# Rotation side work of the expert turns: six reflections per turn in other gaps of the token tiles

## The chip, the cores and the metric

The program runs on one core of a Trainium2 chip. The metric is the device time of one execution in microseconds (us), lower is better. TensorE is the matmul engine, VectorE (DVE) and ScalarE (ACT) do elementwise work, GpSimd (POOL) too, and SyncE (SP) issues the transfers. The engines run side by side and wait for one another on semaphores.

## What is computed

Three transformer blocks and a rotation between the first and the second, on x of 4 x 512 tokens x 288 channels, with a conditioning row for each of the 4 batch entries. The first block has a mixture of four experts as its MLP. The part that matters here, cut from the reference:

```python
# first block, after its attention
hmid = gelu(einsum('tc,ech->eth', xf, w1) + b1)       # 4 experts, 288 -> 1152
eo = einsum('eth,ehc->etc', hmid, w2) + b2            # 1152 -> 288
x = x + g_mlp * einsum('te,etc->tc', cw, eo)
# rotation: needs the QR of P (288 x 64) and the exponential of a 64 x 64 skew matrix per entry
U, _ = jnp.linalg.qr(P)
v = silu(cond) @ W.T + b ; A = skew(v) ; R = expm(A)
z = x @ U ; x = x + (z @ R - z) @ U.T
```

Neither U nor R depends on x. The kernel computes both while the experts run: QR by 64 Householder reflections one after the other and then 18 small stages; the exponential by a norm, 12 terms of a series and 16 squarings.

## The kernel before

Everything is float32 here, and each float32 matmul of the program stands as two records in the trace. The first block's MLP is 16 **turns** q = 0 to 15: four experts, and in each the four batch entries b, so q = 4e + b. A turn handles 512 tokens. On TensorE (`mlp_turn`) it is this, in order:

- FC1, nine chunks m of 128 hidden columns: for m = 0 to 3 two matmuls 128x512 each (`whole_chunks`, L2179), then the four last-row products of these (`tails`, L2186), then chunk 8 with its tail, then chunks 4 to 7 and their four tails. ScalarE applies gelu to each chunk.
- FC2, four token tiles t = 0 to 3 of 128 tokens: nine matmuls 128x288 (L2212) that accumulate in one bank; two banks alternate.

VectorE adds the result of each token tile to x in three instructions (`mlp_out`, L1370, L1373, L1378). The first of them frees the bank (`f2_read`), which TensorE waits for two tiles later.

Between these pieces lie **gaps** with numbers, in which the rotation's steps are placed. In the order of TensorE's program: gaps 0, 1, 2 stand behind the chunks 0, 1, 2; gap 3 behind the tails of chunks 0 to 3; gap 4 behind chunk 8 and its tail; gaps 5, 6, 7 behind the chunks 5, 6, 7; gap 8 behind the last tails; then for tile t gap MH+TB+t = 13+t in the middle (behind the fifth of its nine matmuls) and gap MH+t = 9+t at its end (MH = 9, TB = 4). VectorE walks the same gaps in its own order: gaps 0 to 8, then for each t gap 13+t, `mlp_out` of tile t, gap 9+t. So at the end of a tile VectorE first does `mlp_out` and then the side step, and in the middle of a tile it does the side step first and `mlp_out` of the same tile behind it. The table of what lies in which gap is `rotation_work` (L80 on); both engines read it through `in_gap`.

A **reflection** j goes round three engines. TensorE makes one product (`reflection_of`, L2118, two records) when `hh_upd` says that reflection j-1 is done. VectorE copies it (L1500), forms the square of the norm (L1502), GpSimd takes the root (L776), VectorE goes on from L1523 to L1548, and the last instruction of the terms for j+1 (L1487) raises `hh_upd`. All of it is one chain: reflection j+1 can't begin on TensorE before L1487 of reflection j has ended. Widths shrink with j: the copy of reflection j is 96 x 2 x (64-j). The reflections use the bank psO; everything else of the side work uses psT, but for the QR stages, which come when the reflections are over.

The other side steps: `skew` (L1841 on TensorE, 12 matmuls; the four of a half fill one bank), `skewed` (L1695 on VectorE, reads that bank; skew 4, the first of the second half, waits for it), `norm` in three parts (VectorE L1669 on, and two tiny products on TensorE), `series` (L2240 on TensorE, 8 matmuls, then L1700 on VectorE), `square` (L2247, then L1708 and L1710). Series product 0 waits for the end of norm part 2. After turn 11 VectorE also runs `center_weights(False)` (L1236, L1237, three times each), and only then comes to turn 12.

The loads of the expert weights are issued by SyncE when the turns of the expert before have ended; the eight loads of skew weights follow the skew products.

Of the kernel before, what the change touches and what calls it, by code (L numbers as in the profile page):

```python
# [23 lines left out]
TB = N // P  # L24
# [10 lines left out]
MH = HID // P  # L35
# [20 lines left out]
HH_TURN = 6  # L56
# [25 lines left out]
def rotation_work():  # L82

    gaps = {}

    def work(q, gap, what, i):
        gaps.setdefault((q, gap), []).append((what, i))

    for j in range(D):
        work(2 + j // HH_TURN, (1, 4, 7, MH, MH + TB + 2, MH + 3)[j % HH_TURN], "reflection", j)  # L90
    for i in range(8):
        work(2 + i // 2, (3, 6)[i % 2], "skew", i)
    work(4, 2, "skewed", 0)
    work(6, 2, "skewed", 1)
    for i, (q, gap) in enumerate(((7, 2), (7, 5), (8, 2))):
        work(q, gap, "norm", i)
    for i in range(TAYLOR):
        work(8 + i // 3, (3, 6, MH + 1)[i % 3], "series", i)
    for i in range(SQUARINGS):
        q, k = (12, i) if i < 4 else (13 + (i - 4) // 6, (i - 4) % 6)  # L100
        work(q, ((3, 6, MH + 1, MH + 2) if q == 12 else (1, 3, 5, 7, MH, MH + 1))[k], "square", i)
    work(12, MH + 3, "qr", 0)
    for i in range(1, QR_STAGES):
        work(13 + (i - 1) // 8, (0, 2, 4, 6, 8, 9, 10, 11)[(i - 1) % 8], "qr", i)
    for i, gap in enumerate((2, 6)):
        work(15, gap, "mods", i)
    return gaps


GAPS = rotation_work()  # L110


# [2308 lines left out]
```

## Time and profile before

| | |
|---|---|
| median of 3 runs | 2247.36 us (2247.03 to 2248.31) |
| profiled execution, its time | 2245.96 us |
| profiled execution, its span | 2244.2 us |
| TensorE busy | 91% of the span |
| VectorE, ScalarE, GpSimd busy | 51%, 31%, 13% |
| mean granted TensorE clock | 0.963 |
| turns 2 to 12, which hold the reflections | about 486 to 959 us from the span's start |

Times in the rows are microseconds from the start of the span. "Idle before <-X" in a timeline is the time in which the engine had nothing to do before the instruction, and what ended it. The granted clock of TensorE has two levels, 1.0 for 2.4 GHz and 0.5 for 1.2 GHz; a number between them is the mean of a stretch.

### The profile page before, as it was taken

To read this page: it belongs to the slowest core of one execution; us is meant where nothing else is said; L and a number is where in the kernel's file an instruction comes from. 1 tells how busy PE (TensorE), PEld (TensorE's weight loads), DVE (VectorE), ACT (ScalarE), POOL (GpSimd) and SP (SyncE) were. 2 spreads that over 40 slices of the span, in tenths; PEclk is the share of its full clock that TensorE was granted. 3 is DMA by queue.
4 is the path that set the end of the run, shared out by engine and by line. 5 is a ranking of instruction groups with operands and counts; after the bars stand their busy time and mean duration, and the time that the engine had idled before them with its cause. 6 is when DMAs were issued, how large, how long until landed. Compare 5 with 4: busy or idle time off the path is not lost.

```text
span 2244.2 us, 27224 instructions
## 1 busy us (share of the span) xinstructions
PE 2035.7 (91%) x9816; PEld 1000.5 (45%) x9816; DVE 1139.3 (51%) x3338; ACT 706.8 (31%) x1244; POOL 302.2 (13%) x385
## 2 busy tenths in 40 slices
PE   6889999999999999999966978788999899999999
PEld 2223343555555555665543323233555323333555
DVE  2666665226656665643236565565212576675201
ACT  1354555121011011101111444556121255556220
POOL 2112111100000000000032223211101022121100
PEclk9899999999999999999987999999999899999999
DMA  6244341301200100100012333331202035241000
GB/s 200 74 120 129 101 117 37 118 22 33 73 3 1 51 1 1 37 6 1 0 56 65 98 105 99 100 102 38 79 29 83 3 127 154 84 126 52 21 11 21
DMA packets 139108, 144.60 MB, mean 64 GB/s; under 512 B 22895, under 2 KB 125395, under 8 KB 137823
## 3 DMA queue, kind: packets, MB, share of 16 engines
q1 hardware_dynamic: 138255, 142.28, 21.5%
q8 instruction: 78, 1.28, 0.2%
q10 hardware_dynamic: 720, 0.59, 0.1%
q14 instruction: 55, 0.45, 0.1%
HBM read 96.43 MB, written 45.31 MB: 63 GB/s over the span
## 4 chain that ended last, share of the span: by engine, by line
PE 73%; DVE 9%; DMA 6%; issue 6%; ACT 2%; POOL 2%; SPq 1%; DVEq 0%; ACTq 0%; POOLq 0%
PE ps L2212 19%; PE ps L2179 16%; PE ps L1985 6%; PE ps L1961 5%; PE ps L1970 5%; PE ps L1995 4%; DVE mx L1141 4%; PE ps L2186 3%; PE ps L1903 3%; PE ps L1877 2%; DMA arena<-q_parts 2%; DMA q_parts<-arena 2%; DMA arena<-arena 2%; PE ps L1907 1%; PE ps L1855 1%
## 5 line engine op out<-in xcount | busy, mean ns | idle before, releaser
L1141 DVE TENSOR_REDUCE mx<-ps 128x1 f32<-128x512 f32 x768 | 502.9, 683 | 301.4 <-PE ps L1961 298.6
L984 ACT ACTIVATE arena<-ps 128x512 f32<-128x512 f32 x768 | 430.8, 600 | 457.1 <-PE ps L1970 454.6
L1961 PE MATMUL ps<-arena 108*128 108x512 bf16 x768 | 307.9, 404 | 58.5 <-DVE mx L1141 39.8
L1970 PE MATMUL ps<-arena 111*128 111x512 bf16 x768 | 297.7, 393 | 29.5 <-DMA arena<-arena 14.7
L2212 PE MATMUL ps<-w_a,arena 128*128 128x288 f32 x1152 | 287.0, 408 | 0.2 <-PE ps L1855 0.2
L2179 PE MATMUL ps<-h2T,w_a 128*128 128x512 f32 x576 | 267.4, 606 | 2.8 <-issue 2.3
L2212 PEld LDWEIGHTS ps<-w_a,arena 128*128 128x128 f32 x1152 | 216.4, 190 | 67.0 <-issue 9.5
L1985 PE MATMUL ps<-arena 128*32 128x512 f32 x1536 | 212.8, 627 | 2.1 <-ACT arena L984 2.1
L1054 ACT ACTIVATE arena<-ps,w_a 128x512 f32<-128x512 f32 x144 | 88.4, 688 | 373.1 <-PE ps L2186 373.0
L1970 PEld LDWEIGHTS ps<-arena 111*128 111x128 bf16 x768 | 74.5, 99 | 245.3 <-ACT arena L984 117.3
L1961 PEld LDWEIGHTS ps<-arena 108*128 108x128 bf16 x768 | 75.5, 99 | 207.3 <-DVE mx L1141 154.1
L2179 PEld LDWEIGHTS ps<-h2T,w_a 128*128 128x128 f32 x576 | 105.5, 191 | 124.6 <-issue 117.3
L2212 PE MATMUL ps<-arena 128*128 128x288 f32 x576 | 145.7, 410 | 0.0
L1054 ACT ACTIVATE arena<-ps,arena 128x512 f32<-128x512 f32 x72 | 44.2, 688 | 306.0 <-PE ps L2186 306.0
L2179 PE MATMUL ps<-h2T,arena 128*128 128x512 f32 x288 | 139.7, 624 | 0.0
L1370 DVE TENSOR_TENSOR tmp<-ps,w_a 128x288 f32<-128x288 f32 x64 | 29.1, 455 | 206.1 <-PE ps L2212 206.1
L2212 PEld LDWEIGHTS ps<-arena 128*128 128x128 f32 x576 | 107.4, 190 | 33.2 <-issue 5.0
L793 POOL TENSOR_TENSOR arena<-arena 128x512 f32<-128x512 f32 x48 | 60.9, 1269 | 400.3 <-DMA arena<-inverse_sums 400.3
L1903 PE MATMUL ps<-w_qkv,hT 128*128 128x288 f32 x320 | 100.5, 447 | 15.5 <-DVE arena L1132 9.3
L1995 PE MATMUL ps<-w_proj,arena 128*128 128x288 f32 x384 | 102.1, 409 | 1.6 <-DVE arena L1120 0.8
L776 POOL TENSOR_TENSOR hh<-hh,half 96x1 f32<-96x1 f32 x64 | 34.4, 537 | 478.4 <-DVE hh L1502 478.4
L1903 PEld LDWEIGHTS ps<-w_qkv,hT 128*128 128x128 f32 x320 | 63.5, 207 | 52.0 <-issue 14.6
(215 smaller groups left out, 1914.2 us busy)
## 6 DMA issues: line engine op xcount, KB each, us to landing
arena<-k_parts SPq DMA_DIRECT2D x48, 432.0 KB
arena<-q_parts SPq DMA_DIRECT2D x48, 432.0 KB
arena<-inverse_sums SPq DMA_DIRECT2D x48, 256.0 KB
q_parts<-arena SPq DMA_DIRECT2D x24, 384.0 KB, 2.9
k_parts<-arena SPq DMA_DIRECT2D x24, 384.0 KB, 3.5
q_parts<-arena SPq DMA_DIRECT2D x24, 256.0 KB, 3.8
k_parts<-arena SPq DMA_DIRECT2D x24, 256.0 KB, 3.6
arena<-in_w_skew SPq DMA_DIRECT2D x8, 576.0 KB, 4.5
```

The source lines that it names most:

```text
L793: nc.gpsimd.tensor_tensor(oT[i % OS], oT[i % OS], rb[i % 2], ALU.mult).then_inc(o_ready, 1)
L984: nc.scalar.activation(pT[:, step % 2, j * N:(j + 1) * N], ps[:, k % 3, :], ACT.Exp, scale=SCALE).then_inc(exp_done, 1)
L1054: nc.scalar.activation(hid[:, m, :], hid_bank(m), ACT.Gelu_apprx_tanh, bias=b1[:, m:m + 1]).then_inc(hid_ready.sem, 1)
L1141: v.tensor_reduce(m[:, t * G + j:t * G + j + 1], psM[:, k % 2, :], AX_X, ALU.max).then_inc(max_done, 1)
L1903: mmul(bank[:, 0:C], hT[:, k, tile * P:(tile + 1) * P], w_qkv[:, k, col:col + C], start=(k == 0), stop=False)
L1961: mmul(psM[:, k % 2, :], qT[n % RING][0:KM, j, t * P:(t + 1) * P], kT[n % RING][0:KM, j, :], start=True, stop=True).then_inc(max_mm, 1)
L1970: mmul(ps[:, k % 3, :], kT[n % RING][0:KS, j, kb * P:(kb + 1) * P], qT[n % RING][0:KS, j, :], start=True, stop=True).then_inc(s_mm, 1)
L1985: last = mmul(sums[HP * j:HP * (j + 1), :], vals[u % 2][:, kb, HP * h:HP * (h + 1)], pT[:, i % 2, j * N:(j + 1) * N], start=(kb == 0), sto ...
L1995: last = mmul(bank[:, 0:C], o[:, t * P:(t + 1) * P], w_proj[:, g, :], start=(g == 0), stop=(g == NG - 1))
L2179: mmul(hid_bank(m), w1[:, c * HID + m * P:c * HID + (m + 1) * P], h2T[:, c, bass.ds(b * N, N)], start=(c == 0), stop=False)
L2186: mmul(hid_bank(m), w1[r:r + RS, o:o + P], h2T[r:r + RS, 2, bass.ds(b * N, N)], start=False, stop=True).then_inc(f1_mm.sem, 1)
L2212: last = mmul(psM[:, (t + 1) % 2, 0:C], hid[:, m, t * P:(t + 1) * P], w2[:, m, :], start=(k == 0), stop=(k == MH - 1))
```

## The change

Only the table changes. In each of the turns 2 to 12 the six reflections stand in the gaps 0, 3, 6 of FC1, in the middle of tile 0 (13), at the end of tile 1 (10) and in the middle of tile 3 (16). Before, they stood in gaps 1, 4, 7, at the end of tile 0 (9), in the middle of tile 2 (15) and at the end of tile 3 (12). The skew products go from gaps 3 and 6 to 1 and 4, the norm parts each one gap ahead, series products from 3, 6 and the end of tile 1 to 4, 7 and the end of tile 2, and the four squarings of turn 12 from 3, 6, 10, 11 to 1, 4, 7, 11. The two `skewed` steps keep their gap 2. No instruction is added, removed or resized, and turns 13 to 15 keep their table.

```diff
-        work(2 + j // HH_TURN, (1, 4, 7, MH, MH + TB + 2, MH + 3)[j % HH_TURN], "reflection", j)
+        work(2 + j // HH_TURN, (0, 3, 6, MH + TB, MH + 1, MH + TB + 3)[j % HH_TURN], "reflection", j)
     for i in range(8):
-        work(2 + i // 2, (3, 6)[i % 2], "skew", i)
+        work(2 + i // 2, (1, 4)[i % 2], "skew", i)
     work(4, 2, "skewed", 0)
     work(6, 2, "skewed", 1)
-    for i, (q, gap) in enumerate(((7, 2), (7, 5), (8, 2))):
+    for i, (q, gap) in enumerate(((7, 1), (7, 4), (8, 1))):
         work(q, gap, "norm", i)
     for i in range(TAYLOR):
-        work(8 + i // 3, (3, 6, MH + 1)[i % 3], "series", i)
+        work(8 + i // 3, (4, 7, MH + 2)[i % 3], "series", i)
     for i in range(SQUARINGS):
         q, k = (12, i) if i < 4 else (13 + (i - 4) // 6, (i - 4) % 6)
-        work(q, ((3, 6, MH + 1, MH + 2) if q == 12 else (1, 3, 5, 7, MH, MH + 1))[k], "square", i)
+        work(q, ((1, 4, 7, MH + 2) if q == 12 else (1, 3, 5, 7, MH, MH + 1))[k], "square", i)
```

**TensorE, from the last tiles of turn 3 into turn 4.** The copy width names the reflection: 53 is reflection 11, 52 is reflection 12. Before:

```order
L2118 MATMUL ps<-b_qk,one 96x2x53
L2179 MATMUL ps<-h2T,arena 128x512 x4
L2118 MATMUL ps<-b_qk,one 96x2x52
L2179 MATMUL ps<-h2T,arena 128x512 x4
L2186 MATMUL ps<-h2T,arena 128x512 x4
L1841 MATMUL ps<-arena,silu_wide 32x128 x12
```

Now:

```order
L2118 MATMUL ps<-b_qk,one 96x2x53
L2212 MATMUL ps<-w_a,arena 128x288 x4
L2179 MATMUL ps<-h2T,arena 128x512 x2
L2118 MATMUL ps<-b_qk,one 96x2x52
L2179 MATMUL ps<-h2T,arena 128x512 x2
L1841 MATMUL ps<-arena,silu_wide 32x128 x12
L2179 MATMUL ps<-h2T,arena 128x512 x4
L2186 MATMUL ps<-h2T,arena 128x512 x4
```

Between reflections 11 and 12 stood two chunks of FC1, and now stand four matmuls of FC2 and one chunk. Skew product 4 (the last row before) now comes one chunk behind reflection 12 and no longer behind three chunks and the tails.

**VectorE at the same place**, from the end of reflection 10 to the copy of reflection 11. Before:

```order
L1487 SCALAR_TENSOR_TENSOR b_qk<-b_qk 96x53
L1370 TENSOR_TENSOR tmp<-ps,w_a 128x288
L1373 SCALAR_TENSOR_TENSOR tmp<-tmp,cw,gates 128x288
L1378 TENSOR_TENSOR x<-x,tmp 128x288
L1370 TENSOR_TENSOR tmp<-ps,w_a 128x288
L1373 SCALAR_TENSOR_TENSOR tmp<-tmp,cw,gates 128x288
L1378 TENSOR_TENSOR x<-x,tmp 128x288
L1500 COPY b_qk<-ps 96x2x53
```

Now:

```order
L1487 SCALAR_TENSOR_TENSOR b_qk<-b_qk 96x53
L1370 TENSOR_TENSOR tmp<-ps,w_a 128x288
L1373 SCALAR_TENSOR_TENSOR tmp<-tmp,cw,gates 128x288
L1378 TENSOR_TENSOR x<-x,tmp 128x288
L1500 COPY b_qk<-ps 96x2x53
```

The `mlp_out` of tile 3 has gone from ahead of reflection 11 to behind it.

**TensorE in FC2 of turn 4**, from the tails to the end of tile 3. Before:

```order
L2186 MATMUL ps<-h2T,arena 128x512 x4
L2212 MATMUL ps<-arena 128x288 x9
L2118 MATMUL ps<-b_qk,one 96x2x49
L2212 MATMUL ps<-arena 128x288 x14
L2118 MATMUL ps<-b_qk,one 96x2x48
L2212 MATMUL ps<-arena 128x288 x13
L2118 MATMUL ps<-b_qk,one 96x2x47
```

Now:

```order
L2186 MATMUL ps<-h2T,arena 128x512 x4
L2212 MATMUL ps<-arena 128x288 x5
L2118 MATMUL ps<-b_qk,one 96x2x49
L2212 MATMUL ps<-arena 128x288 x13
L2118 MATMUL ps<-b_qk,one 96x2x48
L2212 MATMUL ps<-arena 128x288 x14
L2118 MATMUL ps<-b_qk,one 96x2x47
L2212 MATMUL ps<-arena 128x288 x4
```

The three products have moved four or five matmuls ahead each, and two of them now split a tile.

## Rows read from the trace of the kernel before

**Rows 1.** The page: busy time of each engine.

```profile
PE 2035.7 (91%) x9816; PEld 1000.5 (45%) x9816; DVE 1139.3 (51%) x3338; ACT 706.8 (31%) x1244; POOL 302.2 (13%) x385
```

**Rows 2.** Waits from 474 to 947 us: total, times, longest.

```profile
PE ps L2118 <- DVE b_qk L1487: 18.2, 10, 2.1
PE ps L2240 <- DVE arena L1687: 1.7, 1, 1.7
```

**Rows 3.** Timeline of TensorE, turns 3 and 4: start, length, [idle before <- what ended it].

```profile
569.83 0.35 PE L2118 MATMUL ps<-b_qk,one 96*96 96x106 f32 x2
570.01 3.62 PE L2179 MATMUL ps<-h2T,arena 128*128 128x512 f32 x8
575.65 0.42 PE L2118 MATMUL ps<-b_qk,one 96*96 96x104 f32 x2 [2.02 <-DVE b_qk L1487]
575.90 3.62 PE L2179 MATMUL ps<-h2T,arena 128*128 128x512 f32 x8
579.45 1.14 PE L2186 MATMUL ps<-h2T,arena 32*128 32x512 f32 x8
581.08 0.86 PE L1841 MATMUL ps<-arena,silu_wide 96*32 96x128 f32 x24 [0.49 <-DVE arena L1695]
...
605.77 0.33 PE L2118 MATMUL ps<-b_qk,one 96*96 96x96 f32 x2
```

**Rows 4.** Timeline of VectorE, the same stretch.

```profile
570.03 0.46 DVE L1370 TENSOR_TENSOR tmp<-ps,w_a 128x288 f32<-128x288 f32 x1 [0.75 <-PE ps L2212]
...
571.45 0.26 DVE L1500 COPY b_qk<-ps 96x106 f32<-96x106 f32 x1
...
575.32 0.27 DVE L1487 SCALAR_TENSOR_TENSOR b_qk<-b_qk 96x52 f32<-96x52 f32 x1
...
580.25 0.68 DVE L1695 TENSOR_TENSOR arena<-ps,arena 128x512 f32<-128x512 f32 x1
...
609.96 0.27 DVE L1487 SCALAR_TENSOR_TENSOR b_qk<-b_qk 96x47 f32<-96x47 f32 x1
```

**Rows 5.** Windows behind three waits; last columns: granted clock, DMA share, GB/s.

```profile
532.00:535.60 3.60, 3.59 (x7) 1.68 (x8) 2.52 (x17) 0.00 (x0) 0.53 (x1) 0.64 0.02 5
575.60:579.50 3.90, 3.85 (x14) 1.66 (x14) 2.70 (x19) 0.00 (x0) 0.53 (x1) 1.00 0.00 0
...
703.00:706.40 3.40, 3.33 (x7) 1.50 (x8) 2.35 (x17) 0.00 (x0) 0.54 (x1) 0.60 0.00 0
```

**Rows 6.** Timeline of TensorE, start of turn 5, after a wait.

```profile
618.27 5.33 PE L2179 MATMUL ps<-h2T,arena 128*128 128x512 f32 x8
623.53 1.14 PE L2186 MATMUL ps<-h2T,arena 32*128 32x512 f32 x8
```

**Rows 7.** Timeline of TensorE, FC2 of turn 7 and one tile of turn 12.

```profile
732.90 0.30 PE L2118 MATMUL ps<-b_qk,one 96*96 96x60 f32 x2
733.04 6.53 PE L2212 MATMUL ps<-arena 128*128 128x288 f32 x26
739.40 0.30 PE L2118 MATMUL ps<-b_qk,one 96*96 96x58 f32 x2
...
943.30 4.61 PE L2212 MATMUL ps<-arena 128*128 128x288 f32 x18
947.85 1.14 PE L2247 MATMUL ps<-arena 64*64 64x64 f32 x16
```

**Rows 8.** Timeline of VectorE, norm part 2 in turn 8.

```profile
749.32 0.14 DVE L1677 COPY arena<-ps 64x1 f32<-64x1 f32 x1
...
751.41 0.42 DVE L1687 COPY arena<-eye 64x512 f32<-64x512 f32 x1
```

**Rows 9.** Timeline of VectorE, start of turn 12.

```profile
920.01 0.74 DVE L1236 TENSOR_REDUCE head_sum<-w_qkv 128x32 f32<-128x576 f32 x1
...
924.74 0.16 DVE L1500 COPY b_qk<-ps 96x8 f32<-96x8 f32 x1
...
928.19 0.22 DVE L1487 SCALAR_TENSOR_TENSOR b_qk<-b_qk 96x3 f32<-96x3 f32 x1
```

## The prediction

> **What bounds the kernel now.** I read the page first. TensorE is busy for 91% of the span, VectorE for 51% [rows 1]. In the expert turns the timeline of TensorE shows matmul behind matmul and no idle time but the waits below, so the turns go at TensorE's pace, and side work costs only where TensorE waits for it. Next come the waits of the stretch with the reflections. TensorE waited 18.2 us in 10 waits for L1487, the last instruction of a reflection, 1.7 us once before series product 0 [rows 2], and 0.5 us once before a skew product [rows 3]: 20.4 us in all. The timeline puts the ten waits in one place, gap 1 of a turn. From the product at the end of tile 3 to the product in gap 1 TensorE has two chunks (569.83 to 573.63), and waits until 575.65 [rows 3]. VectorE's rows say why: at the end of tile 3 it first does `mlp_out` (570.03 to 571.45) and only then reflection 11 (copy at 571.45, L1487 ends at 575.59) [rows 4]. The last thing to read is the clock: behind the wait that ended at 532 it is granted at 0.64 for 3.6 us, so mostly at 1.2 GHz; behind an equally long one, at 575.6, it stays at 1.00 [rows 5]. Windows of that kind show a fall behind four of the ten waits, the first at 532 and the last at 703, where it is 0.60 [rows 5]. Its price: two chunks take 5.26 us at the lower clock (618.27 to 623.53) [rows 6] against 3.55 at the full one (575.90 to 579.45) [rows 3], 1.7 us.
>
> **Part 1, the turn boundary.** The amount of work is the same, so only waits, the clock and seams can change. The last reflection of a turn now starts in the middle of tile 3, with `mlp_out` of tile 3 behind it, no longer ahead. A reflection whose copy isn't held up takes from its product at 605.77 [rows 3] to the end of L1487 at 610.23 [rows 4], 4.46 us, and 0.06 more until the next product starts (575.59 to 575.65): 4.52. TensorE's own work up to gap 0 is the product, 0.18 (569.83 to 570.01), four matmuls of the tile, eight records at 0.245 (6.36 us for 26 from 733.04 to 739.40) [rows 7], 1.96, and one chunk, 1.81 (3.62 for two) [rows 3]: 3.95. The wait is 0.57 where it was 1.97 (turn 5). It falls as the reflections narrow, as before: the mean of the ten was 1.82, 0.15 under this one. So I take ten waits of 0.42, 4.2 us. This rests on the copy not being late. Ahead of it on VectorE are reflection and `mlp_out` from the end of tile 1: `mlp_out` 1.5, reflection 4.1, `mlp_out` of tile 2 1.42 make 7.0, and TensorE comes to the middle of tile 3 after 28 records and a product, 7.0 as well. They meet; being late by some tenths would add those tenths in each turn.
>
> **Part 2, the other reflections.** The chain needs 4.5 to 4.8 us. TensorE's work between products: gap 0 to 3 three chunks and tails, 6.5 (tails 1.07, from 579.45 to the end of work at 580.59 [rows 3]); 3 to 6 four chunks and a tail; 6 to the middle of tile 0 one chunk, tails and ten records, 5.3 and the product 0.25; from there to the end of tile 1 26 records, 6.4; then 7.0. None waits; the tightest has 0.8 to spare. For the reflections of gap 0 and of the end of tile 1 `mlp_out` stands in front of the copy and 1.42 come on top: 6.2 against 6.5 and 7.0. The covers are thin but hold. In the middle of tile 0 the reflection now holds up `mlp_out` of tile 0, which frees the bank for tile 2: freed 4.46 + 0.46 = 4.9 after the product, needed after 26 records and two products, 6.6. Cover 1.7.
>
> **Part 3, the skew products.** Skew product 4 goes to gap 1 of turn 4, but it waits for `skewed`, which VectorE runs in gap 2, behind the reflection of gap 0. Behind the end of reflection 11 VectorE has `mlp_out` 1.42, reflection 12 4.14, L1695 0.68 and 0.15 until TensorE starts: 6.4. TensorE has 0.06, a product 0.25 and a chunk 1.81: 2.1. **A new wait of 4.2 us**, once, in place of 0.5. Queued behind it on TensorE is all of turn 4; nothing can take its place. The other seven skew products read banks long free. On SyncE's queue the skew loads and, behind them, the load of expert 2 come some microseconds sooner, with turns to spare.
>
> **Part 4, norm, series, squarings.** Norm part 2 takes 2.5 us (749.32 to 751.83) [rows 8]. Series product 0 is now in gap 4 of turn 8. VectorE needs 1.42 + 4.0 + 2.5 = 7.9 from the end of reflection 35, TensorE has four chunks, two products and tails, over 9.5: the 1.7 us are gone. In turn 12 VectorE's `center_weights` takes 4.73 (920.01 to 924.74) [rows 9] ahead of reflection 60. It was hidden: reflection 60 ended at 928.41 and its successor's product stood behind gap 4. Now from the end of reflection 59: 1.42 + 4.73 + 3.67 = 9.8 against three chunks 5.4, a squaring 1.07 [rows 7], tails 1.07 and seams 0.3, 7.8. **A second new wait, 2.0 us**, in gap 3 of turn 12.
>
> **Part 5, seams.** Two products per turn instead of one split a tile, and one instead of none stands between matmuls that would otherwise follow one another. The trace has the mid-tile product of turn 7: behind it 26 records go at 0.2446 [rows 7], the pace of the rest. Upper bound: the tile of turn 12 behind a product and ahead of a squaring, 4.55 for 18 (943.30 to 947.85), 0.15 over that pace. 21 moved products give 0 to 3.2 us; I take 1.0, since the nearest row shows none. A gain is excluded to a few tenths, because the same instructions run.
>
> **The clock.** Waits of 0.6 us are far under those of 1.9 to 2.1 behind which it fell, and it held behind the six others, of 1.55 to 2.02. One fall behind the new 4.2 us is likely, one behind the 2.0 us possible. I take one: three falls fewer, 5.1 us. A rule speaks against this term. The Trainium skill, "TensorE: Matmul & The Clock Gate", in the section "A second HAM failure mode: psum-queue depth-cycling", tells of a kernel whose TensorE idles only briefly but often between matmul groups and whose clock swings between its levels all the same. By that rule the short waits would keep their falls or gain more; by the rows they lose them. It is the second and the fourth rival below. This trace agrees with it only in part: four of ten.
>
> **The sum.** Waits 20.4 before; after 4.2 + 4.2 + 2.0 = 10.4, so -10.0. Clock -5.1. Seams +1.0. Net -14.1. Against the profiled execution, 2245.96 us for a span of 2244.2, that is 2231.9; the median of the runs stands 1.4 above it, so **2233.3 us**. Nothing of it should be given back later, since turns 13 to 15 run at TensorE's pace and attention starts when TensorE is done.
>
> **Rivals.**
> 1. The clock falls remain, four in number: -10.0 + 1.0 = -9.0, 2238.4; with the upper bound of the seams 2240.6. For it: the fall at 0.64 and the hold at 1.00 behind equal waits [rows 5] show that length alone doesn't decide.
> 2. The thin covers fail: VectorE comes late to the middle of tile 3 or to gap 3, and 0.5 to 0.9 us come back in each of ten turns, with a fall or two: 2239 to 2244.
> 3. The gain doesn't reach the end, because a later stage starts on a load that kept its time: 2247. Against it: TensorE's waits in this stretch name VectorE only [rows 2].
> 4. Slower: each short wait still brings a fall. With all twelve waits, 12 x 1.7 = 20.4 against 6.8 before is +13.6; -10.0 + 13.6 + 1.0 = +4.6, 2252.0. It decides from about ten falls on (9.0 of gain left over divided by 1.7, and the four there were). Against it: six waits of over 1.5 us had none.
>
> **How the numbers follow.** Forecast 0.66, from 2229 (no fall, no seams, -16.8, and a tenth or two less in each wait) to 2237. Rival 1 0.16, rival 2 0.09, rival 3 0.05, rival 4 0.04. From 2229 to 2241 holds the forecast, rival 1 and half of rival 2, less the tails, about 0.8. A measurement of this kernel tells 0.2% (4.5 us) from no change. Faster: forecast, rival 1 and most of rival 2, 0.90; same 0.07; slower 0.03.
>
> **What would show it.** TensorE's waits for L1487 in gap 0, 0.2 to 0.7 us each; one wait for L1695 of about 4 us near 570; one for L1487 of about 2 us near 910; none before series product 0; turn 12 ends some 14 us sooner. The clock at 1.00 at most turn starts. Wrong would be waits over 1 us at each turn start (part 1), waits inside FC2 (part 2), a clock below 1 behind short waits, or FC2 tiles that take over 4.6 us (part 5).

## The result: 18.7 us faster, where 14.1 were forecast

| | before | changed |
|---|---|---|
| median, six executions each | 2247.78 us | 2229.1 us |
| lowest to highest | 2246.48 to 2250.3 | 2224.34 to 2240.0 |
| span of the profiled execution | 2244.2 us | 2222.5 us |

The ratio is 0.9928, with a 95% interval from 0.9907 to 0.9949, so the kernel is faster by 0.5 to 0.9%. The predicted 2233.3 us lies 4.2 above the median, which lies 0.1 inside the low end of the range, 2229.0 to 2241.0. The median of the changed kernel is less firm than it looks: its six executions spread over 16 us. In nine more (experiment e0) it had a median of 2236.2, 10.2 under the kernel before in the same batch. Over all 15 executions of the changed kernel and 31 more of the kernel before the medians are 2231.3 and 2244.6, 13.3 apart.

The page of the changed kernel, busy time; it answers to [rows 1]:

```profile
span 2222.5 us, 27225 instructions
PE 2027.8 (91%) x9816; PEld 997.3 (45%) x9816; DVE 1137.9 (51%) x3338; ACT 706.0 (32%) x1244; POOL 302.1 (14%) x385
```

The instructions are the same, and TensorE has 7.9 us less of busy time, most of it because less of the work ran at the lower clock, as the rows below show for turns 2 to 12. Its waits in turns 2 to 12 (474 to 935 us: total, times, longest), against [rows 2]:

```profile
PE ps L2118 <- DVE b_qk L1487: 5.1, 9, 1.9
PE ps L1841 <- DVE arena L1695: 4.1, 1, 4.1
```

The waits for L1487 went from 18.2 to 5.1 us, the one before series product 0 is gone, and the one for `skewed` has grown from 0.5 to 4.1. The timeline of TensorE at the start of turn 4, where [rows 3] stood:

```profile
562.53 0.35 PE L2118 MATMUL ps<-b_qk,one 96*96 96x106 f32 x2
562.72 2.12 PE L2212 MATMUL ps<-w_a,arena 128*128 128x288 f32 x8
564.67 1.88 PE L2179 MATMUL ps<-h2T,arena 128*128 128x512 f32 x4
567.11 0.42 PE L2118 MATMUL ps<-b_qk,one 96*96 96x104 f32 x2 [0.56 <-DVE b_qk L1487]
567.37 1.90 PE L2179 MATMUL ps<-h2T,arena 128*128 128x512 f32 x4
573.39 1.51 PE L1841 MATMUL ps<-arena,silu_wide 96*32 96x128 f32 x24 [4.12 <-DVE arena L1695]
```

And VectorE in the same microseconds, where [rows 4] stood:

```profile
562.91 0.26 DVE L1500 COPY b_qk<-ps 96x106 f32<-96x106 f32 x1 [0.19 <-PE ps L2118]
...
566.79 0.27 DVE L1487 SCALAR_TENSOR_TENSOR b_qk<-b_qk 96x52 f32<-96x52 f32 x1
...
566.98 0.45 DVE L1370 TENSOR_TENSOR tmp<-ps,w_a 128x288 f32<-128x288 f32 x1
...
568.51 0.26 DVE L1500 COPY b_qk<-ps 96x104 f32<-96x104 f32 x1
...
572.37 0.27 DVE L1487 SCALAR_TENSOR_TENSOR b_qk<-b_qk 96x51 f32<-96x51 f32 x1
...
572.56 0.68 DVE L1695 TENSOR_TENSOR arena<-ps,arena 128x512 f32<-128x512 f32 x1
```

Read the two together. Reflection 11 has its product at 562.53 and its copy at 562.91, with VectorE idle ahead of it, and ends at 567.06; TensorE got to gap 0 at 566.55 and waited 0.56. Behind reflection 11 VectorE has `mlp_out`, reflection 12 and L1695, until 573.24, and TensorE, one chunk further, waits 4.12 for it. The other waits for L1487 at a turn's start get shorter with the reflections. The first and the eighth of them, and the one in turn 12:

```profile
526.62 0.44 PE L2118 MATMUL ps<-b_qk,one 96*96 96x116 f32 x2 [0.64 <-DVE b_qk L1487]
...
815.60 0.35 PE L2118 MATMUL ps<-b_qk,one 96*96 96x32 f32 x2 [0.15 <-DVE b_qk L1487]
...
908.57 0.33 PE L2118 MATMUL ps<-b_qk,one 96*96 96x6 f32 x2 [1.92 <-DVE b_qk L1487]
```

VectorE behind the end of turn 11, against [rows 9]:

```profile
898.45 0.22 DVE L1487 SCALAR_TENSOR_TENSOR b_qk<-b_qk 96x4 f32<-96x4 f32 x1
...
900.11 0.75 DVE L1236 TENSOR_REDUCE head_sum<-w_qkv 128x32 f32<-128x576 f32 x1
...
904.85 0.16 DVE L1500 COPY b_qk<-ps 96x8 f32<-96x8 f32 x1
...
908.30 0.22 DVE L1487 SCALAR_TENSOR_TENSOR b_qk<-b_qk 96x3 f32<-96x3 f32 x1
```

`center_weights` holds up the copy of reflection 60 to 904.85, and TensorE waits 1.92 us for the end of reflection 60.

**Where the 21.7 us between the two spans went.** Turns 2 to 12 took 472.4 us before (486.6 to 959.0) and take 456.9 now (484.3 to 941.2). The first row below is the kernel before, the second the changed one; after the length stand the busy times of TensorE, its weight loads, VectorE, ScalarE and GpSimd, then the granted clock:

```profile
486.59:959.00 472.41, 452.10 (x1967) 267.12 (x1966) 290.31 (x1508) 62.09 (x100) 34.39 (x64) 0.99 0.09 25
```

```profile
484.34:941.20 456.86, 447.57 (x1967) 264.83 (x1966) 289.32 (x1508) 61.97 (x100) 34.41 (x64) 0.99 0.09 26
```

That is 15.5 us: 11.0 of idle time (20.3 to 9.3) and 4.5 of busy time. Most of the 4.5 is the clock. At a mean granted clock c TensorE does (1 - c) x the length of a stretch less work than at 1.00. The four falls before cost 1.7 us each (0.83 over 10 us, four times), 6.8 together; the one fall now costs 2.9 (0.51 over the 5.9 us behind the long wait): 3.9 less. The other 6.1 us between the spans lie where nothing was changed: 2.2 ahead of turn 2 and 3.9 behind turn 12. TensorE's busy time there is 1.6 and 1.8 us less, with the same instructions; the rest is idle time, and what made it shorter isn't shown. e0 shows how much these parts scatter.

### The profile page after: what moved, and what is told of

It reads as the page before. It is cut to its first block, busy times and chain, and to the rows that moved or that the text cites. A ratio compares the mean times of both kernels' runs of the same rounds, so it can differ in the third digit from the quotient of the medians.

```text
span 2222.5 us, 27225 instructions
## 1 busy us (share of the span) xinstructions
PE 2027.8 (91%) x9816; PEld 997.3 (45%) x9816; DVE 1137.9 (51%) x3338; ACT 706.0 (32%) x1244; POOL 302.1 (14%) x385
## 4 chain that ended last, share of the span: by engine, by line
PE 74%; DVE 9%; issue 6%; DMA 6%; ACT 2%; POOL 2%; SPq 1%; ACTq 0%; DVEq 0%; POOLq 0%
PE ps L2212 18%; PE ps L2179 16%; PE ps L1985 6%; PE ps L1961 5%; PE ps L1970 5%; PE ps L1995 4%; DVE mx L1141 4%; PE ps L2186 3%; PE ps L1903 3%; PE ps L1877 2%; DMA q_parts<-arena 2%; DMA arena<-arena 2%; DMA arena<-q_parts 1%; PE ps L1907 1%; PE ps L1855 1%
## 5 line engine op out<-in xcount | busy, mean ns | idle before, releaser
L1903 PE MATMUL ps<-w_qkv,hT 128*128 128x288 f32 x320 | 101.0, 449 | 15.5 <-DVE arena L1132 9.3
```

What stands on the lines that cost most here:

```text
L1903: mmul(bank[:, 0:C], hT[:, k, tile * P:(tile + 1) * P], w_qkv[:, k, col:col + C], start=(k == 0), stop=False)
```

## The experiments

All were compared with the kernel before on the same chip: e1, e2, e3 and e6 together (its median there 2243.23 over 17 executions), e0, e4, e5 and e7 together (2246.38 over 14).

### e0: the changed kernel once more

No edit.

> The changed kernel once more, for its spread and for what the runs differ in. Its six times lay between 2224.3 and 2240.0, those of before within 4 us. Theory C (the spread is falls of the clock outside the changed stretch, about 1.7 us each): time goes down with the mean granted clock at about the rate (1 - clock) x span, and a trace of a slower run has its waits in turns 2 to 12 unchanged. Rival: waits inside turns 2 to 12 vary by run (a copy that comes late): then the boundary waits of this trace differ from 0.1-0.6.

Measured: median 2236.2 (2228.04 to 2239.95, 9 executions), ratio 0.9944 (0.9925 to 0.9963). The profiled execution took 2239.23 us, 14.9 more than the profile above. Its waits in turns 2 to 12 are the same to a few hundredths; the last of them and the clock behind it and behind the long one:

```profile
573.57 1.51 PE L1841 MATMUL ps<-arena,silu_wide 96*32 96x128 f32 x24 [4.11 <-DVE arena L1695]
...
908.32 0.33 PE L2118 MATMUL ps<-b_qk,one 96*96 96x6 f32 x2 [1.93 <-DVE b_qk L1487]
```

```profile
573.50:580.00 6.50, 6.43 (x32) 3.16 (x32) 0.00 (x0) 0.00 (x0) 0.00 (x0) 0.62 0.38 91
908.30:912.00 3.70, 3.69 (x7) 1.38 (x8) 3.10 (x17) 0.61 (x2) 0.54 (x1) 0.67 0.34 76
```

Behind the 1.93 us wait the clock fell here (0.67); in the other trace of the same kernel, behind 1.92 us, it didn't:

```profile
908.50:912.00 3.50, 3.43 (x13) 1.44 (x14) 2.93 (x16) 0.85 (x3) 0.54 (x1) 1.00 0.41 90
```

Here the fall was also a long one: from 900 to 925 us the clock is granted at 0.80, which costs 5.0 us of work, against 1.00 in the other trace. So the stretch took 461.3 us in place of 456.9, with idle time of 9.3 in both. Of the 14.9 us between the two traces 4.4 lie there, against theory C, and 10.3 behind turn 12, where nothing was changed. The rows are the first trace and e0's from the end of turn 12 on:

```profile
941.20:2222.50 1281.30, 1147.98 (x5623) 543.36 (x5621) 597.19 (x1276) 445.70 (x788) 190.18 (x218) 0.96 0.21 64
```

```profile
945.80:2237.40 1291.60, 1160.80 (x5623) 549.03 (x5621) 596.00 (x1276) 446.35 (x788) 190.23 (x218) 0.95 0.21 63
```

The same 5623 records take 12.8 us more of TensorE's time in e0. In the rest theory C holds: over the 93 executions of this study with a recorded clock, (1 - mean clock) x span goes from 71 to 114 us, and within the kernels taken together one microsecond more of it goes with 0.77 us more of time (0.54 to 1.12 in the single ones). In the kernel before it reaches from 78 to 97, and its time from 2235 to 2255. That one is no steadier than the changed kernel; its first six executions happened to lie close.

### e1: one number

```diff
-(1, 4, 7, MH, MH + TB + 2, MH + 3)[j % HH_TURN]
+(1, 4, 7, MH, MH + TB + 2, MH + TB + 3)[j % HH_TURN]
```

> The kernel before with one number of the table changed: the last reflection of a turn goes from the end of tile 3 to its middle; everything else stays. Theory T (the gain is the turn boundary, where VectorE did mlp_out of tile 3 ahead of the reflection): in gap 1 TensorE reaches the next product 5.7 us after the last one, the chain takes 4.5 and is up to 1.3 late, so the wait falls from 1.8 to 0.1-0.3 us, ten times; the 0.5 and 1.65 us waits stay and 1.6 us stays in turn 12. Waits 20.4 -> about 5.5, no or one fall of the clock: -15 -5 to -7, 2226 to 2230. Rival S (the spacing of all six and the new place of the others bring it): no more than a third of the gain, 2241 or above.

Measured: median 2224.0, ratio 0.991 (0.9883 to 0.9938), the fastest of the four kernels of its batch. The whole of TensorE's waits in turns 2 to 12 and the stretch itself:

```profile
PE ps L2240 <- DVE arena L1687: 2.0, 1, 2.0
PE ps L1841 <- DVE arena L1695: 1.2, 1, 1.2
```

```profile
486.13:934.30 448.17, 444.91 (x1968) 266.09 (x1967) 288.80 (x1508) 62.10 (x100) 34.41 (x64) 1.00 0.09 26
```

All ten boundary waits are gone, even the 0.1 to 0.3 that theory T left, and so is the 1.6 expected in turn 12. The two others grew, from 0.5 to 1.2 and from 1.7 to 2.0: TensorE no longer waits in gap 1, while VectorE has `mlp_out` of tile 3 (568.96 to 570.46) in front of the next reflection, whose copy in turn 4 stands 1.22 behind its product (569.27 to 570.49). That leaves 3.2 us where 5.5 were expected, and the median lies 2 us under the range given. The stretch takes 448.2 us, 24.2 less than before. Rival S is out: of the changes to the table, the move of one reflection in six carries the gain. By the traces it gains more than the whole change (448.2 us against 456.9 and 461.3); the intervals of the two ratios overlap.

### e2: the reflections alone

The reflection line of the diff, without the others.

> The reflections in their new gaps, skew, norm, series and squarings where they were before. Theory T: ten boundary waits of 0.1-0.6 (3.2 us together), no wait for skewed in turn 4, about 0.9 before series product 0, and 3.0 in turn 12, since no squaring lies ahead of gap 3: 7.1 us in place of 9.2 in the changed kernel, and no fall of the clock in turn 4. 2 to 4 us under the changed kernel: 2225 to 2228. Rival: the other rows' moves are needed for the gain; then it is slower than the changed kernel by several us.

Measured: median 2229.8, ratio 0.9948 (0.9931 to 0.9966). Waits:

```profile
PE ps L2118 <- DVE b_qk L1487: 6.2, 8, 3.2
PE ps L2240 <- DVE arena L1687: 0.5, 1, 0.5
```

6.7 us against 7.1 expected: no wait for `skewed`, 3.2 in turn 12, 0.5 before the series. The time shows no difference to the changed kernel that one could rely on (0.9948 here, 0.9944 and 0.9928 there), because 2.5 us of waits are less than its clock varies by. The 2229.8 lies above the 2225 to 2228 expected. The fall in turn 4 is gone, as said, but the one behind the 3.2 us wait in turn 12 is the longest in turns 2 to 12 of any trace: from 902.3 to 916.2 us the clock is granted at 0.51, 6.8 us of work, and the stretch takes 459.8.

### e3: the others alone

The other lines of the diff, without the reflections.

> The reflections where they were before, the other side steps in their new gaps. Theory T: all ten boundary waits of 1.55 to 2.07 stay; skew product 4 now stands in the gap of reflection 12 and waits some 5.2 us for skewed (0.5 before); the 1.65 before series product 0 goes: +3, and perhaps one fall more of the clock: 2249 to 2253. Rival S: a third or more of the gain shows here, 2241 or under.

Measured: median 2248.9, ratio 1.0026 (1.0008 to 1.0043): slower, by some 6 us. Waits:

```profile
PE ps L2118 <- DVE b_qk L1487: 18.2, 10, 2.1
PE ps L1841 <- DVE arena L1695: 5.0, 1, 5.0
```

As theory T had it. By the traces the stretch takes 474.9 us, 2.4 more than before, where +3 was expected; the rest of the 6 us is outside it. The moves of the small steps cost, and the reflections pay for them.

### e6: VectorE's order at the boundary taken back

```diff
                     for t in range(TB):
-                        in_gap(q, MH + TB + t)
+                        if t < 3:
+                            in_gap(q, MH + TB + t)
                         mlp_out(0, q, b, e, t)
+                        if t == 3:
+                            in_gap(q, MH + TB + t)
```

> The changed kernel, with TensorE's order as it is, but VectorE takes the last reflection of a turn behind mlp_out of tile 3 as before. Theory T (VectorE's order at the boundary is what costs): the copy stands 3.5 us behind the product, the wait in gap 0 goes from 0.1-0.6 to about 3.7 us, ten times: +33 us and, if waits of this length bring the clock down as those of 1.9 to 2.1 did, up to ten falls of 1.7 us: 2262 to 2280. Rival (the place on TensorE decides, VectorE's order does not): within 3 us of the changed kernel.

Measured: median 2277.0, ratio 1.0159 (1.014 to 1.0179). Line numbers are shifted by up to three here. Waits, and TensorE and VectorE at the start of turn 4:

```profile
PE ps L2121 <- DVE b_qk L1487: 37.3, 10, 4.0
```

```profile
568.03 0.35 PE L2121 MATMUL ps<-b_qk,one 96*96 96x106 f32 x2
568.21 2.12 PE L2215 MATMUL ps<-w_a,arena 128*128 128x288 f32 x8
570.17 1.88 PE L2182 MATMUL ps<-h2T,arena 128*128 128x512 f32 x4
575.99 0.66 PE L2121 MATMUL ps<-b_qk,one 96*96 96x104 f32 x2 [3.94 <-DVE b_qk L1487]
```

```profile
570.37 0.46 DVE L1370 TENSOR_TENSOR tmp<-ps,w_a 128x288 f32<-128x288 f32 x1 [2.15 <-PE ps L2215]
...
571.80 0.26 DVE L1500 COPY b_qk<-ps 96x106 f32<-96x106 f32 x1
```

The product is ready at 568.4 and VectorE idles 2.15 us, because tile 3 isn't finished and `mlp_out` stands in front of the copy. TensorE's order is that of the changed kernel; only VectorE's differs, and ten waits of 3.5 to 4.0 are the result. The place on TensorE alone gains nothing. The clock fell at every one of the ten waits, in some before the wait had ended, and the stretch took 509.6 us. Of the 52.7 us over the changed kernel's 456.9, 30.1 are idle time and 22.6 busy time of the same instructions.

### e4, e5 and e7: closing what is left

e4 takes the skew products to gaps that VectorE's `skewed` is done for:

```diff
-        work(2 + i // 2, (1, 4)[i % 2], "skew", i)
+        work(2 + i // 2, (4, 7)[i % 2], "skew", i)
```

> The changed kernel with the skew products in gaps 4 and 7 in place of 1 and 4. The wait of 4.1 us for skewed in turn 4 goes, and with it the fall of the clock behind it (1.7 to 3.4): 4 to 7 us under the changed kernel. Rival: TensorE would have waited elsewhere in turn 4 (the next reflection), the gain is under 1 us.

e5 also splits `center_weights(False)`:

```diff
+    for i in range(NC3):
+        work(9 + i, 5, "center", i)
...
-                if e == 2:
-                    center_weights(False)
```

with the sum and the subtraction of one of the three weight chunks as VectorE's step "center".

> As e4, and center_weights(False) no longer stands as one piece of 4.7 us on VectorE behind turn 11 but in three of 1.6 us in gap 5 of turns 9, 10 and 11. The wait of 1.9 us in turn 12 goes: 2 us under e4, 6 to 9 under the changed kernel. Rival: the pieces delay reflections and the wait moves to gap 6 of those turns: same as e4.

e7 is e5 with another table:

```diff
-(0, 3, 6, MH + TB, MH + 1, MH + TB + 3)[j % HH_TURN], "reflection"
+(1, 4, 6, MH + TB, MH + 1, MH + TB + 3)[j % HH_TURN], "reflection"
-(4, 7)[i % 2], "skew"
+(5, 8)[i % 2], "skew"
-((7, 1), (7, 4), (8, 1))
+((7, 2), (7, 5), (8, 2))
-(4, 7, MH + 2)[i % 3], "series"
+(5, 8, MH + 2)[i % 3], "series"
-(1, 4, 7, MH + 2) if q == 12
+(3, 5, 8, MH + 2) if q == 12
-        work(9 + i, 5, "center", i)
+        work(9 + i, 2, "center", i)
```

> A table in which every chain is covered: reflections in gaps 1, 4, 6, the middle of tile 0, the end of tile 1 and the middle of tile 3; skew in 5 and 8, norm 2, 5, 2, series 5, 8 and the end of tile 2, squarings of turn 12 in 3, 5, 8 and the end of tile 2; the pieces of center_weights in gap 2 of turns 9 to 11. Expected waits of TensorE for the side work in turns 2 to 12: under 1 us (9.2 in the changed kernel), no fall of the clock there: 3 us under e5, 9 to 13 under the changed kernel, 2216 to 2221. Rival: with the boundary closed the wait turns up between gap 6 and the middle of tile 0, up to 1 us a turn: same as e5.

Measured, with TensorE's idle time in turns 2 to 12 of the profiled execution:

| | median | ratio to before (95%) | turns 2 to 12 | idle there |
|---|---|---|---|---|
| e0, changed kernel | 2236.2 | 0.9944 (0.9925 to 0.9963) | 461.3 | 9.3 |
| e4 | 2226.65 | 0.9900 (0.9876 to 0.9925) | 449.1 | 5.2 |
| e5 | 2221.1 | 0.9884 (0.9862 to 0.9906) | 447.1 | 3.2 |
| e7 | 2219.8 | 0.9873 (0.9849 to 0.9896) | 443.3 | 0.0 |

The stretch of e4, e5 and e7:

```profile
486.17:935.30 449.13, 443.97 (x1968) 263.92 (x1967) 289.23 (x1508) 62.05 (x100) 34.43 (x64) 1.00 0.09 26
```

```profile
485.25:932.40 447.15, 443.90 (x1968) 263.91 (x1967) 289.13 (x1508) 62.05 (x100) 34.45 (x64) 1.00 0.09 26
```

```profile
487.64:930.90 443.26, 443.26 (x1968) 263.99 (x1966) 290.36 (x1508) 62.04 (x100) 34.43 (x64) 1.00 0.09 27
```

Each step took the wait that it was made for: 4.1, 2.0, and 3.2. In e7 TensorE is busy from the first to the last microsecond of the stretch, at full clock. Its median is 1.3 us under e5's, within what the clock elsewhere scatters; by the trace it is 3.9 shorter there. It is faster than both kernels of this study: 1.3% under the one before, with an interval from 1.0 to 1.5%. The rivals of e4, e5 and e7, that the wait would turn up somewhere else, are out. In time, e4 and e5 gained more than was expected of them: e4 9.6 us under e0 and 4.6 under the changed kernel's 15 executions (4 to 7 expected), e5 another 5.6 (2 expected), e7 another 1.3 (3 expected). The traces have 12.2, 2.0 and 3.9 for the same steps; 5.0 of the 12.2 is the fall of the clock behind the 1.9 us wait in turn 12, which e0's trace has and e4's has not.

## Why the prediction was right, point by point

**Part 1, the turn boundary: right.** 0.57 was worked out for turn 5 and 0.50 measured. The waits fall from 0.64 to 0.15, and the last two (0.09 and 0.02, from the end of the chunk to the product) are too short for the view of the waits; together 3.1 us against 4.2. The term was too large by 0.07 in each wait: TensorE's own work up to gap 0 is 4.02 (562.53 to 566.55) and not 3.95, since the chunk, taken at 1.81, ends 1.88 behind its start. The cover ahead of it held: the copy in the middle of tile 3 came 0.38 behind its product, with VectorE idle for 0.19. e6 shows that VectorE's order at this place is the mechanism, and e1 that the move of this one reflection is enough.

**Part 2, the other reflections: right.** No wait for a reflection between gap 0 and the middle of tile 3 but the one of part 4 in turn 12, none inside FC2.

**Part 3, the skew product: right.** 4.2 forecast, 4.12 measured, 4.11 in e0; e4 removes it alone, and e2, with skew in gap 3, never has it.

**Part 4: right.** The wait before series product 0 went, as said. 2.0 forecast in turn 12, 1.92 measured; e5 removes it by splitting the piece that I named. Together: 10.4 forecast, 9.2 measured.

**Part 5, seams: the sign was off, by two microseconds at most.** I took +1.0. Turns without a fall of the clock compare directly. Before, from 833.75 to 876.98, 43.23 less a wait of 1.62 is 41.61; now turn 10 (815.60 to 857.20) takes 41.60 less a wait of 0.09, 41.51, and turn 9 (773.94 to 815.60) 41.66 less 0.15, 41.51. So a seam costs nothing, or -0.1 a turn. One cause is in the rows: a product behind the tails takes 0.26 us until the next chunk starts, one between two chunks 0.17, and the table has more of the second kind now: the product of gap 7 stood in front of the tails (0.21 in turn 10, from 851.06 to 851.27), the one of gap 6 stands between two chunks (0.12 in turn 10, from 873.24 to 873.36). The two in the changed kernel's turn 4:

```profile
581.67 0.42 PE L2118 MATMUL ps<-b_qk,one 96*96 96x102 f32 x2
581.93 1.90 PE L2179 MATMUL ps<-h2T,arena 128*128 128x512 f32 x4
...
590.86 0.34 PE L2118 MATMUL ps<-b_qk,one 96*96 96x100 f32 x2
591.03 1.91 PE L2179 MATMUL ps<-h2T,arena 128*128 128x512 f32 x4
```

**The clock: right in kind, its price was not.** Forecast: one fall in place of four, 5.1 us. It took every fall at the 1.7 us of the four before. In the first trace there is one fall, as forecast, but a longer one, and the term is 3.9 (6.8 to 2.9). In e0 there are two, behind both long waits, 2.5 and 5.0, and the term is a loss of 0.7. This is the term that was mis-sized, and the least certain one. It was also the least needed: the rest of the forecast, waits and seams, is -9.0, and the traces have -11.0 of idle time, and less than 1 us gained in the rest. The rule of the Trainium skill that I weighed against this term ("TensorE: Matmul & The Clock Gate", "A second HAM failure mode: psum-queue depth-cycling": brief but frequent idling makes the clock swing) didn't come true here: behind the 40 waits of up to 0.64 us in the changed kernel, e0, e2, e4 and e5, which stand some 40 us apart, no fall began. Rival 4 needed ten. The prediction calls that rule its second and fourth rival; by their terms it is the first and the fourth.

**The sum.** -14.1 forecast. In turns 2 to 12 it was -15.5 in one trace (idle -11.0, clock -3.9, the rest -0.6) and -11.1 in the other (-11.0, +0.7, -0.8); the medians of many executions are 13.3 apart, those of the first six 18.7. What the six had beyond the forecast is from parts of the program that weren't touched, and that 2229.1 still lies in the range, by 0.1 us, is luck. Rival 1, that the clock gives nothing back, is what e0's trace shows (7.5 us against 6.8 before), rival 2's waits didn't appear, and rival 3 is refuted by the time from turn 13 to the end, which doesn't grow with the gain: 1285.2 us before, 1281.3 and 1291.6 in the two traces of the changed kernel, 1286.9 in e7, whose stretch is 29 us shorter than before, and 1288.6 in e6, whose stretch is 37 longer. My range was made from the changed stretch alone; it should have had the scatter of the rest in it, 20 us from the lowest to the highest of 31 executions of the kernel before, which three executions hid.

## What to carry to other kernels

A chain of small steps that goes round two engines costs the main engine only where its period is longer than the work between two of its products. Look for the one place where another job of the second engine stands in front of the next link, and place the link half a tile sooner, so that the job runs behind it: that one number of e1 gained all that this change gained, and the rest of the table only had to keep its covers. Each step moved ahead must be checked against the order of the engine that it waits for: the skew product moved past its partner, and `center_weights` lost its cover, and both prices could be read beforehand from four durations.

## What the runs showed of the hardware

- **The clock behind waits of TensorE**, counted in turns 2 to 12 of the ten traces. At waits of 3.2 us and more it fell each time: ten times in e6, at the 4.1 us wait in both traces of the changed kernel, behind 3.2 in e2, and at 5.0 in e3. In some of them it was down before the wait had ended. At waits of 1.55 to 2.07 it fell 9 times in 26: four in eleven in the kernel before, twice in ten in e3, once in one of two traces of the changed kernel at the same place (0.67 and 1.00 above), once each in e1 and e6, and not in e4. Behind 40 waits of up to 0.64 us no fall began. What decides in the middle range isn't shown; the same wait of the same program had a fall in one execution and none in another.
- **A fall can cost more than the wait ahead of it.** The four in the kernel before cost 1.7 us of work each, the one behind 1.93 us in e0 5.0 (0.80 over 25 us), the one behind 3.2 in e2 6.8 (0.51 over 13.9 us). So a wait of 2 us costs 2 to 7 us.
- **The scatter of this one-core program goes mostly with the clock.** Executions of the kernel before lie up to 20 us (0.9%) apart, in step with their mean granted clock (0.77 us for each microsecond of (1 - clock) x span, over all kernels). What part of the clock's falls elsewhere in the program could be removed was not tried.
